# Four attentions in steps of four heads, and a ternary MLP turned token-major, in an eight-core token tower

## The chip, the cores and the metric

The kernel runs on one Trainium2 chip. Each of its eight cores works on one batch element of its own with the same program; the cores share nothing but the memory that the weights are read from. The metric is the device time in microseconds of the slowest core, as the median of several runs.

## The reference

Every core takes one (256 tokens x 256 channels) activation `h` through nine layers, each added to a residual after a layer norm (the first has its own):

```python
h = tok_mixer(x)                                  # AFT-like mixer
h = h + attn_L0(ln(h))    # 16 heads of 16, mask: fenwick positions, all causal
h = h + ffn_L0(ln(h))     # ternary weights, gelu, layer norm over 1024, ternary weights
h = h + attn_L1(ln(h))    # 16 heads, full
h = h + ffn_L1(ln(h))     # channel mixer
h = h + attn_L2(ln(h))    # 16 heads, causal, relative bias
h = h + ffn_L2(ln(h))     # expert choice, 16 experts and a shared one
h = h + attn_L3(ln(h))    # 16 heads, full, latent keys and values, decay
h = h + ffn_L3(ln(h))     # attention experts

# L2: logits = (q k^T + q rel_key[clip(j - i + 511)]) / 4, causal
# L3: latent = (x W_k + x W_v) W_down;  k = latent W_up_k;  v = latent W_up_v
#     logits = (q k^T / 16) * exp(-0.01 |i - j|)
# L0 ffn: y = W_proj3 @ (ln(gelu(W_fc3 @ x)) * w + b)
```

## The kernel before

Each layer is a stage of its own: a block of five engine programs that starts when all engines have left the block before it, the DMA issues of SP included. The stages in order are tok, a0, f0, a1, f1, a2, moe, a3, f3; in the profile's names an "a" in front (a_ps, a_xT) is an attention stage and an "f" an MLP stage. There is no planner; every engine's order is the order in which its program is written. Each stage begins with `Norm`: statistics on DVE (L144 to L154), a square root on ACT (L139), eight warming matmuls on PE (`keep_clock`, L172) and four transposes (L164).

- **a0, a2 and a3** use `attention`. q and k are split into a high and a low fp32r part, and selecting matmuls (L555) stack the parts of two heads into 96 rows (`Stacks`), so that one fp32r matmul of 96 rows (L576) gives full precision. A step `u` is two heads; there are 8 steps.
- a0 is `kind="mask"`: row-wise scores with the mask added by a matmul of `sel_identr` and `maskr` (L575), row maxima on DVE (L929), maxima turned into two more rows of the stack (L587, L951), key-wise scores (L602) with mask matmuls (L606), exponentials on ACT (L816), values (L650). DVE and POOL also round the ternary weights of f0 in this stage (`aside`, L1391 to L1395 and L1405, L1406).
- a2 is `kind="bias"`: the products with the relative keys (L616) are copied out, written to DRAM and read back with a skew as bias, in 16 writes (L483) and 16 reads (L489) of 256 or 128 KB; scores plus bias and row minima come from one DVE instruction per tile (L942), exponentials (L826), transposes of the weights on PE (L635), their copies on ACT and DVE (L837, L961), values (L650).
- a3 is `kind="mult"`: the same, with a matrix of decays in place of the bias. `w_sum` is made on POOL, then kv, latent, k and v are projected in turn (L517, L523, L529, L532).
- **a1** uses `quad_attention`: q and k of one quad of heads lie in four bands of 32 rows (16 real rows and zeros or the maxima), in plain fp32. A step `n` is four heads; there are 4 steps: `scores` (L1108), `maxima` (L1268), `turn_maxima` (L1120), `add_rows` (L1274), `key_scores` (L1130), exponentials (L1227), `values` (L1144), then `turn` (L1154), `normalize`, `turn_back` (L1160), `project_out` (L1166). `turn_maxima(0)` waits for v to be read, since both use bank 4.
- **f0**, `ternary_mlp`, works feature-major: 8 chunks of up products (L1475), gelu, a square on DVE (L1536), sums over the features with matmuls of ones (L1485), the weighted copies high and low (L1513, L1539) and the down products (L1492); the constants of the second layer norm come from 16 matmuls each on 128 equal columns (L1464).
- **SP** issues all the loads. In tok it issues those of tok, f0, a0, f1, moe, f3 and the first six blocks of the ring of expert weights (L2301, L2305).

## Time and profile before

| | |
|---|---|
| runs | 419.7, 423.13, 430.02 us; median 423.13 |
| profiled execution | 419.53 us |
| spans of its cores | 403.7 to 417.7 us, core 2 the longest |
| busy on core 2 | PE 347.4, PEld 267.7, DVE 201.9, ACT 172.9, POOL 82.8 us |
| DMA | 53.57 MB, 27,899 packets |

The span of the slowest core ends 1.8 us short of the execution's own time. PE is matmul, PEld the loading of its weights, which overlaps it. The page's chain of waits is followed back only through the last stage, since each stage starts at a barrier that all engines reach.

### The profile page before, as it was taken

How to read it: one execution, taken by the hardware profiler on the slowest of the kernel's cores; microseconds unless marked ns; L12 is line 12 of the kernel's file. 1: busy time of each engine (PE TensorE's matmuls, PEld its weight loads, DVE VectorE, ACT ScalarE, POOL GpSimd, SP SyncE). 2: the span in 40 equal slices, each digit the busy share in tenths (PEclk: the TensorE clock that was granted, in tenths of full speed). 3: DMA queues.
4: the chain of work that ended last, by engine and by line, in shares of the span. 5: the costliest groups of instructions: out<-in, count | busy, mean ns of one | idle time of the engine just before them, and what ended most of it. 6: DMA issues, size and time to landing. Idle time of an engine off the chain costs nothing. (4 is left out here: it accounts for less than half of the span.)

```text
span 417.7 us, 6423 instructions; the slowest of 8 cores (403.7 to 417.7 us)
## 1 busy us (share of the span) xinstructions
PE 347.4 (83%) x2251; PEld 267.7 (64%) x2251; DVE 201.9 (48%) x542; ACT 172.9 (41%) x347; POOL 82.8 (20%) x78
## 2 busy tenths in 40 slices
PE   7763899888897888987998988987498987499995
PEld 7353798667574466877875763334477657499883
DVE  1453943244565435545455550010328846975447
ACT  4431453445154541533773311121348946445042
POOL 0603950001020000100000000000300005599624
PEclk9966999999998888777688778889599999989999
DMA  7999960006062012079600699999991000000000
GB/s 151 298 205 334 333 222 1 2 4 124 2 128 43 2 47 104 1 179 258 170 2 0 198 326 345 337 339 164 338 368 71 2 2 0 0 2 1 2 0 25
DMA packets 27899, 53.57 MB, mean 128 GB/s; under 512 B 4346, under 2 KB 21051, under 8 KB 25052
## 3 DMA queue, kind: packets, MB, share of 16 engines
q1 hardware_dynamic: 27868, 53.17, 43.5%
q8 instruction: 18, 0.29, 0.3%
q14 instruction: 13, 0.11, 0.1%
HBM read 49.75 MB, written 3.41 MB: 127 GB/s over the span
## 5 line engine op out<-in xcount | busy, mean ns | idle before, releaser
L1004 POOL MEMSET a_v<- 128x1024 f32 x3 | 2.9, 951 | 194.8 <-POOLq L93 194.8
L2024 PE MATMUL f_ps<-f_w,f_x 128*128 128x384 f32 x192 | 35.1, 343 | 7.0 <-DVE f_acc L2188 5.4
L2024 PEld LDWEIGHTS f_ps<-f_w,f_x 128*128 128x128 f32 x192 | 34.5, 194 | 7.5 <-issue 7.5
L2242 POOL TENSOR_TENSOR f_w<-ring,f_w 128x768 fp32r<-128x768 f32 x16 | 28.9, 1840 | 52.2 <-ACT f_w L2073 45.8
L172 PE MATMUL a_ps<-ident_load_ident 128*128 128x128 f32 x88 | 16.3, 355 | 17.5 <-PEq L93 17.5
L172 PEld LDWEIGHTS a_ps<-ident_load_ident 128*128 128x128 f32 x88 | 15.3, 266 | 18.7 <-issue 18.7
L2191 DVE SCALAR_TENSOR_TENSOR f_acc<-f_ps,f_rw,f_acc 128x384 f32<-128x384 f32 x30 | 18.1, 617 | 9.8 <-PE f_ps L2024 9.7
L635 PE MATMUL a_ps<-ident_load_ident,a_space 128*128 128x128 f32 x112 | 17.6, 301 | 3.3 <-ACT a_space L826 2.6
L575 PE MATMUL a_ps<-a_maskr,sel_identr 128*128 128x128 f32 (+1 forms) x64 | 18.5, 319 | 2.0 <-ACT stacks_k L808 1.5
L1787 PE MATMUL moe_ps<-ring,moe_xg 128*32 128x512 f32 x128 | 17.6, 700 | 1.1 <-ACT moe_back L1852 1.1
L576 PE MATMUL a_ps<-stacks_k,stacks_q 96*128 96x128 f32 (+1 forms) x64 | 17.9, 300 | 0.0
L172 PE MATMUL f_ps<-ident_load_ident 128*128 128x128 f32 x128 | 17.2, 286 | 0.8 <-PEq L93 0.8
L1918 DVE TENSOR_TENSOR moe_shT<-moe_sact,moe_ps 128x512 f32<-128x512 f32 x4 | 2.7, 687 | 31.1 <-PE moe_ps L1796 15.8
L635 PEld LDWEIGHTS a_ps<-ident_load_ident,a_space 128*128 128x128 f32 x112 | 14.0, 154 | 4.8 <-issue 2.2
L650 PE MATMUL a_ps<-a_space,a_v 128*32 128x256 f32 (+1 forms) x128 | 16.9, 389 | 0.0
L172 PEld LDWEIGHTS f_ps<-ident_load_ident 128*128 128x128 f32 x128 | 16.0, 200 | 1.3 <-issue 1.2
L131 ACT ACT_TABLE_LOAD x6 | 7.7, 1283 | 21.5 <-PEq L93 21.5
L575 PEld LDWEIGHTS a_ps<-a_maskr,sel_identr 128*128 128x128 f32 x64 | 13.7, 214 | 3.9 <-ACT stacks_k L808 2.1
L826 ACT ACTIVATE a_space<-a_bias,a_nmax 128x128 f32<-128x128 f32 (+1 forms) x32 | 11.9, 443 | 6.6 <-DMA a_rel<-a_space 4.7
L2086 ACT ACTIVATE f_w<-ring 128x768 fp32r<-128x768 f32 x14 | 11.3, 837 | 7.7 <-PE f_ps L2024 7.7
L942 DVE CUSTOM_DVE_ANT_0 a_bias<-a_ps,a_bias 128x128 f32<-128x128 f32 (+1 forms) x32 | 9.5, 353 | 9.8 <-PE a_ps L576 5.6
L576 PEld LDWEIGHTS a_ps<-stacks_k,stacks_q 96*128 96x128 f32 x64 | 13.8, 216 | 0.0
(403 smaller groups left out, 806.5 us busy)
## 6 DMA issues: line engine op xcount, KB each, us to landing
ring<-in_ring SPq DMA_DIRECT2D x22, 1024.0 KB, 15.3
ring<-in_ring SPq DMA_DIRECT2D x22, 512.0 KB, 13.8
a_rel<-a_space SPq DMA_DIRECT2D x8, 256.0 KB, 6.0
a_bias<-a_rel SPq DMA_DIRECT2D x8, 256.0 KB, 7.1
ring<-in_f_wfcT SPq DMA_DIRECT2D x1, 1024.0 KB, 12.4
f_f_wprojT<-in_f_wprojT SPq DMA_DIRECT2D x1, 1024.0 KB, 13.9
a_rel<-a_space SPq DMA_DIRECT2D x8, 128.0 KB, 4.7
a_bias<-a_rel SPq DMA_DIRECT2D x8, 128.0 KB, 5.8
```

The lines of the kernel that those rows point to most:

```text
L172: nc.tensor.matmul(bank[:, 0:P], ident[:, :], ident[:, :], start=True, stop=True)
L575: nc.tensor.matmul(to, identr[:, :], maskr[:, s, 0:width[s]], start=True, stop=False)
L576: last = nc.tensor.matmul(to, qstack[0:ROWS, u, s * P:(s + 1) * P], kstack[0:ROWS, u, j, 0:width[s]], start=not masked, stop=True)
L635: last = nc.tensor.transpose(ps[:, T_BANKS[(HU * u + j) % len(T_BANKS)], to:to + P], pr[:, u % SLOTS, j, off[s] + k * P:off[s] + (k + 1) * ...
L650: last = nc.tensor.matmul(ps[32 * r:32 * r + 32, O_BANK, first_q[k]:S], v[:, k, HU * u + j, :], prT[:, u % SLOTS, j, koff[k]:koff[k] + S - ...
L826: last = nc.scalar.activation(pr[:, u % SLOTS, j, c], z[:, u % z.shape[1], j, c], ACT.Exp, bias=nmax[:, u, j, s:s + 1], scale=-rest if kin ...
L942: last = nc.vector.tensor_tensor_reduce(z[:, u % z.shape[1], j, c], ps[:, bank + j, c], m, sign, start, op0, op1, nmax[:, u, j, s:s + 1])
L1787: last = nc.tensor.matmul(ps[CAP * j:CAP * (j + 1), bank + n, :], xg[:, k, e, :], ring.weights(1 + e)[n][:, k, :], start=(k == 0), stop=(k ...
L2024: last = nc.tensor.matmul(ps[:, n % RING, 0:QKV], x_parts[a][:, k, s * P:(s + 1) * P], w_parts[b][:, e % SLOTS, k, :], start=(k + i == 0), ...
L2086: nc.scalar.activation(w_parts[0][:, e % SLOTS, :, :], wqkv(e), ACT.Copy).then_inc(w_high, 1)
L2191: last = nc.vector.scalar_tensor_tensor(acc[:, s, :], y, rw[:, s, e:e + 1], acc[:, s, :], ALU.mult, ALU.add)
L2242: nc.gpsimd.tensor_tensor(w_parts[1][:, e % SLOTS, :, :], wqkv(e), w_parts[0][:, e % SLOTS, :, :].bitcast(F32), ALU.subtract)\
```

## The change

`attention`, `selectors` and `Stacks` go. a0 uses `quad_attention`, which gets a causal and a masked form and takes the rounding aside; a2 and a3 use a new `row_attention` with four heads per step. In all attention stages the bias of the output is added to `h` in place (on POOL, after the normalised copy is made) instead of to a copy `hb`. `quad_attention` takes bank 5 for v, so that `turn_maxima(0)` no longer waits for v, and `key_scores(0)` does instead. `ternary_mlp` becomes token-major. a0, a2 and a3 load one more vector, `bvT` (256 single values, as a1 has it).

```diff
 # quad_attention, scores of a quad; key_scores has 12 such mask matmuls of 128 columns
+                if masked:
+                    for r in range(R):
+                        for s in range(TS):
+                            nc.tensor.matmul(ps[:, r, off[s]:off[s] + width[s]], half.identr[:, :], maskr[:, s, 0:width[s]],
+                                             start=(s == 0), stop=False, skip_group_check=True)
                 for s in range(TS):
                     for r in range(R):
-                        last = nc.tensor.matmul(ps[:, r, s * S:(s + 1) * S], q[rows(r), n, s * P:(s + 1) * P], k[rows(r), n, :],
+                        last = nc.tensor.matmul(ps[:, r, off[s]:off[s] + width[s]], q[rows(r), n, s * P:(s + 1) * P], k[rows(r), n, 0:width[s]],
...
+            if aside is not None:
+                aside.round_on_dve(dve, 0)        # ahead of the copies of k
...
             for n in range(QUADS):
                 maxima(n)
                 add_rows(n)
+                if n == 0 and aside is not None:
+                    aside.round_on_dve(dve, 1)
```

```diff
 # row_attention (new), a2: one write and one read of 768 KB per quad, rows of 6 KB
+                for step in range(QUADS + 1):
+                    if step < QUADS:
+                        sp.wait_ge(rel_act, step + 1)
+                        sp.wait_ge(rel_dve, step + 1)
+                        sp.dma_start(flat(step, 0, R * W), rel_out[:, step, :, :].rearrange("p r c -> p (r c)")).then_inc(rel_sent[step], 16)
+                    if step >= 1:
+                        sp.wait_ge(rel_sent[step - 1], 16)
+                        sp.dma_start(z[:, step - 1, :, :].rearrange("p r c -> p (r c)"), flat(step - 1, P - 1, R * W - 1)).then_inc(bias_in[step - 1], 16)
 # PE, both kinds
+            for n in range(QUADS):
+                if n + 1 < QUADS:
+                    scores(n + 1)
+                else:
+                    turn(0)
+                    turn(1)
+                transpose_weights(n)
+                if n >= 1:
+                    values(n - 1)
 # ACT, both kinds
+            for n in range(QUADS):
+                exp(n, 0)
+                exp(n, 1)
+                if n >= 1:
+                    copy_weights(n - 1, 2)
+                exp(n, 2)
+                exp(n, 3)
+                copy_weights(n, 0)
+                if n >= 1:
+                    copy_o(n - 1)
 # a3: (W_k + W_v) turned and summed by 8 matmuls, then times W_down, so that one product gives the latent rows
+                for m in range(KD):
+                    for c in range(KD):
+                        for i, t in enumerate("kv"):
+                            last = nc.tensor.matmul(ps[:, LAT_BANKS[0], m * D + c * P:m * D + (c + 1) * P], w[f"{name}_w{t}"][:, c, m * P:(m + 1) * P],
+                                                    ident[:, :], start=(i == 0), stop=(i == 1))
 # a3, ACT: the square root of the norm stands behind the copy of that sum
+                norm.load_table()
+                act.wait_ge(sum_done, 1)
+                nc.scalar.activation(sumT[:, :, :], halves(ps[:, LAT_BANKS[0], :]), ACT.Copy).then_inc(sum_read, 1)
+                norm.std_on_act(act)
```

In a3 POOL also negates the maxima, four short instructions of 4 values in pairs of heads, and a quad's weights, exponentials and z share one buffer of two slots.

```diff
 # ternary_mlp, PE
-            for f in range(KF):
-                for k in range(KD):
-                    for part in range(2):
-                        last = nc.tensor.matmul(ps[:, f // 2, (f % 2) * S:(f % 2 + 1) * S], fc3[:, k, f * P:(f + 1) * P], xT[part][:, k, :],
-                for row, t in zip(SUM_ROWS, (gT[:, k, :], g2T(k, 1)[:, 0, :])):
-                    last = nc.tensor.matmul(ps[row:row + 32, SUM_BANK, 0:S], ones[:, 0:32], t,
+                for k in range(KD):
+                    for part in range(2):
+                        last = nc.tensor.matmul(ps[:, 2 * half + s, :], xT[part][:, k, s * P:(s + 1) * P], fc3[:, k, half * HALF:(half + 1) * HALF],
+                for s in range(TS):
+                    last = nc.tensor.transpose(ps[:, T_BANKS[k], s * P:(s + 1) * P], g[:, s, k * P:(k + 1) * P], ident[:, :])
 # DVE: sums of a token by statistics over its own row
-                nc.vector.tensor_tensor(g2T(2 * n, 2), gT[:, to, :], gT[:, to, :], ALU.mult).then_inc(g2_ready, 1)
+                return nc.vector.bn_stats(stats[:, s, half, :], g[:, s, half * HALF:(half + 1) * HALF])
```

The constants of f0 now come from 8 matmuls with 4 columns of weights (`rows_done`) and two with a 4-row picking matrix.

## Rows read from the trace of the kernel before

**Rows 1.** Spans and granted clock: core, us, mean granted TensorE clock.
```profile
core 2: 417.7 us, clock 0.877
```

**Rows 2.** Core 2 by stage: length; busy PE, PEld, DVE, ACT, POOL; clock, DMA, GB/s.
```profile
0.00:38.00 38.00, 22.43 (x71) 16.87 (x71) 12.67 (x36) 13.85 (x24) 6.94 (x21) 0.86 0.91 237
38.00:90.20 52.20, 46.95 (x358) 39.01 (x358) 26.52 (x49) 20.66 (x44) 19.24 (x11) 0.97 0.40 136
90.20:114.90 24.70, 21.43 (x161) 16.51 (x161) 12.75 (x32) 10.99 (x23) 1.66 (x1) 1.00 0.27 55
114.90:152.30 37.40, 30.35 (x271) 20.49 (x271) 17.98 (x36) 16.73 (x35) 2.72 (x5) 0.86 0.24 48
...
166.30:227.50 61.20, 55.40 (x328) 44.94 (x329) 30.76 (x109) 30.94 (x69) 2.29 (x3) 0.74 0.41 104
227.50:298.20 70.70, 56.74 (x385) 32.23 (x383) 17.53 (x48) 14.66 (x28) 0.08 (x1) 0.78 0.92 280
298.20:345.30 47.10, 43.30 (x282) 32.31 (x282) 29.05 (x109) 30.39 (x68) 3.47 (x4) 0.94 0.36 132
```

**Rows 3.** The same columns on core 7, its stages a1 and a2.
```profile
115.50:150.30 34.80, 27.32 (x271) 18.83 (x271) 17.85 (x34) 16.64 (x35) 2.73 (x5) 1.00 0.20 52
...
163.20:215.80 52.60, 44.43 (x328) 35.59 (x329) 30.61 (x108) 30.50 (x69) 2.28 (x3) 1.00 0.43 121
```

**Rows 4.** Core 2 in order of time, end of tok: start, us, what, idle before.
```profile
16.93 0.78 SPq L63 DMA_DIRECT2D a_a_bqk<-in_a_bqk  x1
...
35.37 2.17 SPq L2305 DMA_DIRECT2D ring<-in_ring  x1
...
37.99 0.75 DVE L144 BATCH_NORM_STATS2 a_ln_stats<-h 128x6 f32<-128x256 f32 x2 [5.91 <-PEq L93]
```

**Rows 5.** Core 7 in order of time, a1's steps of four heads.
```profile
126.68 0.20 PEld L1120 LDWEIGHTS a_ps<-ident_load_ident,a_nmax 128*128 128x128 f32 x2 [1.15 <-issue]
...
131.04 0.74 PEld L1108 LDWEIGHTS a_ps<-a_k,a_q 32*128 32x128 f32 x16 [0.17 <-issue]
...
131.80 0.85 PEld L1130 LDWEIGHTS a_ps<-a_q,a_k 32*128 32x128 f32 x16
...
132.26 2.36 DVE L1268 TENSOR_REDUCE a_nmax<-a_ps 128x4 f32<-128x1024 f32 x2 [0.68 <-PE a_ps L1108]
...
134.67 0.20 PEld L1120 LDWEIGHTS a_ps<-ident_load_ident,a_nmax 128*128 128x128 f32 x2 [0.45 <-DVE a_nmax L1268]
...
139.23 1.08 ACT L1227 ACTIVATE a_prT<-a_ps 128x512 f32<-128x512 f32 x2
...
141.53 0.59 PEld L1144 LDWEIGHTS a_ps<-a_prT,a_v 128*32 128x32 f32 x16 [0.33 <-issue]
```

**Rows 6.** Core 2, a0: two masked score loads in order of time.
```profile
62.31 0.19 PEld L575 LDWEIGHTS a_ps<-a_maskr,sel_identr 128*128 128x128 f32 x1
...
62.42 0.19 PEld L576 LDWEIGHTS a_ps<-stacks_k,stacks_q 96*128 96x128 f32 x1
```

**Rows 7.** Core 2, a0 grouped: operation xcount, busy us, mean ns, idle before.
```profile
L1406 DVE SCALAR_TENSOR_TENSOR ternary_proj<-f_f_wprojT,ternary_limit,ternary_low 128x1024 fp32r<-128x1024 f32 x2 | 3.3, 1652 | 0.1
...
L1405 DVE TENSOR_SCALAR ternary_low<-f_f_wprojT,ternary_limit 128x1024 f32<-128x1024 f32 x2 | 2.9, 1431 | 0.0
```

**Rows 8.** Core 2, f0 in order of time: down products of two chunks, one apart.
```profile
107.19 0.54 PEld L1492 LDWEIGHTS f_ps<-ternary_proj,f_gw 128*128 128x128 f32 x4 [0.41 <-issue]
...
108.41 0.54 PEld L1492 LDWEIGHTS f_ps<-ternary_proj,f_gw 128*128 128x128 f32 x4 [0.41 <-issue]
```

**Rows 9.** Core 2, a2: the reductions with bias; min/median/max ns, first and last start.
```profile
L942 DVE CUSTOM_DVE_ANT_0 a_bias<-a_ps,a_bias x32: 277/354/421, 193.6 to 215.3; 128x128 f32<-128x128 f32 x16, 128x256 f32<-128x256 f32 x16
```

**Rows 10.** Core 2, a2: issues of the large bias reads, KB, us to landing.
```profile
a_bias<-a_rel SPq DMA_DIRECT2D x8, 256.0 KB, 7.1
```

**Rows 11.** Core 2, a3: the reductions with decay, columns as in rows 9.
```profile
L942 DVE CUSTOM_DVE_ANT_0 a_z<-a_ps,a_a_matrix x32: 410/419/425, 316.5 to 333.6; 128x256 f32<-128x256 f32 x32
```

**Rows 12.** Core 2, a3 grouped, columns as in rows 7: the exponentials.
```profile
L826 ACT ACTIVATE a_space<-a_z,a_nmax 128x256 f32<-128x256 f32 x32 | 13.5, 496 | 0.0
```

More of the change, by code:

```diff
@@ L176, in halves, with tok_mixer @@
     return bank.rearrange("p (k t) -> p k t", k=2)
-def tok_mixer(nc, dram, w, h, ident, one, loads, sel_program, stacks, ternary, half):
+def tok_mixer(nc, dram, w, h, ident, one, loads, ternary, half):
     F, H = 64, 4
@@ L1033, in on_dve, with quad_attention @@
         last.then_inc(self.ready, 1)
-def quad_attention(nc, w, h, ident, one, half, name, scale, loads=()):
+def quad_attention(nc, w, h, ident, one, half, name, scale, causal=False, masked=False, loads=(), aside=None):
     QUADS, R = 4, 4
-    W = 2 * S
-    X_BANKS, Q_BANKS, K_BANKS, V_BANK, ROWS_BANK, O_BANK, KEYS = (0, 1), (4, 6), (5, 7), 4, 4, 1, 4
+    width = [P, S] if causal else [S, S]
+    off = [0, width[0]]
+    W = width[0] + width[1]
+    first_q = [P * c if causal else 0 for c in range(TS)]
+    koff = [0, S]
+    X_BANKS, Q_BANKS, K_BANKS, V_BANK, ROWS_BANK, O_BANK, KEYS = (0, 1), (4, 6), (5, 7), 5, 4, 1, 4
     TURN_BANKS, NT_BANKS, Y_BANKS = (0, 2, 3, 2), (0, 3), (4, 5)
@@ L1493, in _ @@
                                                 start=(k + part == 0), stop=(k + part == KF))
-            last.then_inc(y_done, 1)
-            pe.wait_ge(sums_read, 1)
-            for s in range(TS):
-                last = nc.tensor.transpose(ps[:, T_BANK, s * 64:(s + 1) * 64], sums[64:P, s * P:(s + 1) * P], ident[64:P, 64:P])
-            last.then_inc(turned, 1)
-            keep_clock(nc, ps[:, 1, :], ident, 5)
+                    if k == KF - 1:
+                        last.then_inc(y_done, 1)
+            ternary.wait(pe)
+            for k in range(KF):
+                last = nc.tensor.matmul(ps[0:4, R_BANK, 0:D], ternary.lnwb[:, k, :], proj3[:, k, :], start=(k == 0), stop=(k == KF - 1))
+            last.then_inc(rows_done, 1)
+            norm.on_pe(pe, [ps[:, X_BANK, :]], ident, xt_done)
+            pe.wait_ge(rows_read, 1)
+            for n in range(2):
+                last = nc.tensor.matmul(ps[:, C_BANK, n * D:(n + 1) * D], ternary.pick[0:4, n:n + 1].broadcast_to([4, P]), rows[:, :],
+                                        start=True, stop=True)
+            last.then_inc(c_done, 1)
+            pe.wait_ge(x_ready, 1)
+            up(0, 0)
+            up(0, 1)
+            up(1, 0)
+            turn(0)
+            turn(1)
+            turn(2)
+            up(1, 1)
+            turn(3)
+            turn(4)
+            turn(5)
+            for k in range(KF):
+                down(k)
+                if k in (1, 2):
+                    turn(k + 5)
         @block.scalar
@@ new lines, in _ @@
+            sums(0, 0)
+            sums(0, 1)
+            sums(1, 0)
+            low(0)
+            low(1)
+            ch.link(sums(1, 1))
+            for s in range(TS):
+                last = nc.vector.bn_aggr(mv[:, s, :], stats[:, s, :, :])
+            ch.link(last)
+            nc.vector.tensor_scalar(mean[:, :], mv[:, :, 0], -1.0, None, ALU.mult)
+            nc.vector.tensor_scalar(var[:, :], mv[:, :, 1], EPS, None, ALU.add).then_inc(var_ready, 1)
+            for k in range(2, KF):
+                low(k)
@@ L1555, in _ @@
+            dve.wait_ge(c_read, 2)
+            for s in range(TS):
+                dve.wait_ge(y_done, s + 1)
+                last = nc.vector.scalar_tensor_tensor(y1[:, s, :], c[:, :], mean[:, s:s + 1], ps[:, Y_BANK + s, 0:D], ALU.mult, ALU.add)
             ch.link(last)
```

1224 lines of the change are left out of this document (498 added, 726 removed).

## The prediction

> **What bounds the kernel now.** I read the spans first [rows 1], then the busy time by stage [rows 2], since no engine works across a stage's barrier: the page's 83% of PE is an average over nine stages and says nothing on what one change is worth. The stages that the change touches are a0 (52.2 us), f0 (24.7), a1 (37.4), a2 (61.2) and a3 (47.1), 222.6 of 417.7 us. In a0 and a3 PE is busy for 90% of the stage at a clock of 0.97 and 0.94, so matmul work bounds them. a1 is the best witness: it already has four heads in 32-row bands, and on core 7 at clock 1.00 it takes 34.8 us against 52.2 for a0 [rows 2, 3]. Two stages are bounded by transfers: moe has its DMA engines 92% busy over 70.7 us [rows 2], and tok ends when SP has issued its last load at 37.5 us, after DVE had idled for 5.9 us [rows 4]. Of these neither gets shorter by a faster attention; the ring's remaining weights can only start in moe, so I move that stage whole.
>
> **The change part by part**, on core 2 at the times of its stages.
>
> *tok.* Three small programs (selectors on POOL, ones on ACT) leave, all under the loads: nothing. One load of 256 single values joins SP's list ahead of the late ring loads. The nearest row is a_a_bqk with 0.78 us of issue, the loads that queue at the end take up to 2.17 [rows 4]. I take +1.0, from 0.4 to 2.2.
>
> *a0.* Take a1's step on core 7 [rows 5]: the weight loads of 16 score records are 0.74 us, of the key scores 0.85 (0.70 once narrowed to 384 columns), of the values 0.59; DVE needs 2.36 us for the maxima, and the step is 134.67 - 130.68, which is 4.0 us, DVE and the scores in turn. Causal width takes the maxima down by a quarter to 1.85. But the mask now needs 8 matmuls ahead of the scores and 12 ahead of the key scores. A 128-row load comes every 0.11 us [rows 6], so 8 cost 0.9 and 12 cost 1.35 us. Each passage from bands to 128 rows or back leaves PE 0.17 to 0.45 us without issue [rows 5]; there are five in a step in place of three. Per step: 0.9 + 0.17 + 0.65 for scores, 0.33 + 1.35 + 0.17 + 0.7 for keys, 0.33 + 0.55 for values, 0.45 + 0.2 for the turned maxima, 5.8 us, with completions 6.0. So a0 becomes PE-bound at 6.0 us a step: three steps cost 3 x (6.0 - 4.1), 5.7 us over a1, and the last key scores 1.5 more. The rounding on DVE, 1.43 + 1.65 us twice [rows 7], stands once ahead of the copies of k, which had been waiting for the projection, and moves the first scores by 1.8 us, and once between two maxima, where PE has 2.3 us of masks and keys to do; with the first masks I book 2.7 us in all. From 34.8 - 0.8 (below) + 2.7 + 5.7 + 1.5, less 0.6 for narrower exponentials: 43.3, a gain of 8.9. Bounds: 12 if the masks hide under DVE, 5 if each passage costs as much as the largest gap.
>
> The Trainium skill, "TensorEngine Tiling (Array Packing)", section Key Properties, says that a change of tiling mode drains the engine. That speaks against this change, and the gaps ahead of L1144 and L1120 [rows 5] agree. By the rule a masked step drains five times where a stacked one drained twice; without it the passages, some 1.6 us of the 6.0, would go.
>
> *a1.* `turn_maxima(0)` stood 1.15 us without issue, for v [rows 5]; after it the reading of v lies beside scores(1). That is worth 0.8 us (up to 1.1, or nothing if the key scores then wait for v). The copy hb costs nothing either way, POOL idles.
>
> *f0.* One chunk takes 1.22 us of PE, 8 of them [rows 8], of which the four down loads are 0.54 and the rest is sums and two passages. Token-major, the sums go to DVE statistics (four of 128x512) and each chunk needs two transposes, 0.23 us, and 0.5 of down products. The end is then set by ACT and DVE: eight high and eight low parts at about 0.45 us each. Walking the order: first gelu at +6.1 us, last gelu at +10.8, last low part at +15, last down product +15.6, two sums and two scalings +18. With the barrier 19.4, so -5.3 (3 to 7).
>
> *a2.* The norm gains 0.9 us since POOL no longer adds hb beside it. The first reduction stands at +27.3 on core 2 [rows 9]; stacks, 8 relative products and 12 selecting matmuls lie ahead of it. Afterwards: relative products until +10, k and v until +14.7, scores(0) at +16.8. The bias of quad 0 is one write and one read of 768 KB. A read of 256 KB took 7.1 us in a crowd [rows 10]; moe moves 280 GB/s [rows 2], by which 768 KB are 2.8 us of bytes; I take 4.8 us for a way, between the two. The first write can go at +8, so the first bias is there at +18, the last, eighth transfer at +31, where the fourth reduction wants it at +31: close, 1.5 us booked. A step is then ACT: eight exponentials, two copies and a copy of o that waits for the values, 5.3 to 5.9 us, against 6.0 per four heads of PE now. I get 48 us at full clock where core 7 has 52.6 [rows 3]. On core 2 the clock of 0.74 costs 61.2/52.6; with ACT as bound about half of that stays, 53. Gain 8.2 (2 if the bias is late, 13 if the clock is granted).
>
> *a3.* The reductions start at +18.3 now [rows 11] and take 17.1 us for 8 pairs. The new front is shorter by the stacks, but the root of the norm waits for the sum of weights on ACT, made by 16 cold records on PE, and costs 2.3 us. First reduction at +12.5. Steps are ACT's: eight exponentials of 0.42 (group mean 0.50 with overlap [rows 12]), two copies 0.57, o 0.38 and 1.0 of waiting for the values, 5.9 against 5.1 now. So 5.8 gained in front, 2 lost in the steps: 43.0, gain 4.1 (1.5 to 6).
>
> f1, moe and the last stage: nothing.
>
> **Sum.** 1.0 - 8.9 - 5.3 - 0.8 - 8.2 - 4.1 = -26.3, on the profiled execution 419.5 - 26.3 = 393.2. The median of the runs is 1.0086 times that execution, so 397 us.
>
> **Rivals.**
> (1) *The row stages wait.* Bias traffic late by a transfer per quad and a0's passages at their largest: a0 gains 5, a2 2, a3 1.5, with f0 and a1 as above: -13.6, 409 us. For it: the load of z in order behind a write in SP's program. Against: rows of 6 KB and half the passages of data through ACT.
> (2) *More than booked.* Masks hidden (12), a2 at full clock on all cores (13), a3 6, f0 7, less 1: -38, 385 us. For it: core 7 ran a1 and a2 at 1.00. Against: core 2 did not.
> (3) *Slower: the clock.* Bands leave PE idle more often, and the chip grants 1.2 GHz for longer. The place is a2 and moe: core 2's a2 at 0.74 is 8.6 us longer than core 7's at 1.00 [rows 2, 3]. If a0, a1, a2, a3 and moe each paid 8.6, the 43 us would exceed the gain: 440 us. It decides from the fourth such stage. Against it: a1, which has just this form, was granted 1.00 on core 7.
> (4) *The bands do not run side by side.* Then 16 records would take four times 0.74 us; a1 excludes it for the same instruction, the 128-row masks between are new. At 2.2 us more for each of 20 groups (8 in a0, 8 in a2, 4 in a3), +44 less 26: 441 us.
>
> **How the numbers follow.** Chances: the forecast 0.60, (1) 0.16, (2) 0.17, (3) 0.04, (4) 0.03. The forecast's own range is 390 to 404; to leave out no more than 2 in 10 it reaches toward both neighbours, 387 to 408. 2% (8.5 us, about what a measurement of this kernel can tell) lies at 414.7: faster takes the forecast, (1) and (2), less a little of (1)'s tail, 0.92; same 0.04; slower 0.04.
>
> **What the changed profile would show.** a0 between 41 and 46 us, its steps 6 us apart with PE having no wait on the maxima; rounding visible between the first two maxima. f0 below 20.5 with DVE's last low part at +15. a2's first reduction at +18 and DVE waiting for a read no more than 2 us. a3's first reduction at +12.5, ACT waiting for values once per step. moe as long as now, its DMA above 90% busy. The forecast is wrong if the masks' 128-row matmuls cost more than 0.11 us beside bands, if the bias of quad 1 lands later than +24, or if the slowest core is one whose clock fell in stages where it was full.

## The result, and the profile after

The changed kernel takes 401.19 us (median of 4 runs, 399.13 to 403.85) against 422.16 us for the kernel before on the same chip. The ratio is 0.954, with a 95% interval of 0.940 to 0.968; it is taken over the executions in which both halves of the chip took about equally long (two of the four after, three of the four before), since in the others one half is slower whatever the kernel. The forecast was 397 us, with 387 to 408 as its range. The time fell in that range, but not all of the steps behind it held, and their errors have opposite signs: on the slowest core a3, the last stage and tok came out 8, 6 and 5 us too long, and a0, f0, a1, f1 and a2 together 9 us shorter than forecast.

The profiled execution took 403.85 us. Cores 2 to 7 show, from about 220 to 237 us of their spans on and for some 150 to 160 us, a granted clock that stands at 0.81, between the two levels of 1.2 GHz (0.50 in these rows) and 2.4 GHz (1.00), and cores 0 and 1 never do; cores 2 and 3 before had the same from 124 to 286 us, from a1 into moe. It is called the stretch at 0.81 below. First the spans of the profile after: core, us, mean granted clock [rows 1].

```profile
core 0: 374.7 us, clock 0.913
...
core 4: 401.8 us, clock 0.846
```

Core 4 by stage, the columns of [rows 2]: length; busy PE, PEld, DVE, ACT, POOL; clock, DMA, GB/s.

```profile
0.00:43.80 43.80, 21.79 (x70) 15.71 (x70) 12.79 (x36) 10.00 (x21) 1.45 (x5) 0.72 0.84 213
43.80:85.40 41.60, 36.05 (x350) 28.66 (x350) 20.61 (x39) 14.73 (x35) 20.26 (x14) 0.96 0.46 164
85.40:102.80 17.40, 14.25 (x97) 12.03 (x97) 12.14 (x33) 11.05 (x23) 0.00 (x0) 1.00 0.26 77
102.80:136.70 33.90, 27.19 (x271) 18.96 (x271) 17.91 (x36) 16.64 (x35) 2.71 (x5) 1.00 0.18 55
...
149.20:201.50 52.30, 41.13 (x345) 29.16 (x346) 25.50 (x102) 26.46 (x62) 2.89 (x6) 0.87 0.35 121
201.50:272.50 71.00, 53.18 (x384) 28.74 (x382) 17.41 (x47) 14.60 (x28) 0.00 (x0) 0.83 0.83 278
272.50:323.80 51.30, 41.82 (x260) 27.21 (x260) 24.44 (x97) 26.60 (x61) 4.71 (x14) 0.71 0.30 122
323.80:401.80 78.00, 67.59 (x339) 64.05 (x339) 45.88 (x111) 29.92 (x55) 46.30 (x34) 0.81 0.01 4
```

The same for a3 and the last stage of core 0, whose clock stands at 0.50 or 1.00 and never at 0.81:

```profile
252.80:301.40 48.60, 38.30 (x260) 25.59 (x260) 24.29 (x97) 26.43 (x61) 4.72 (x14) 0.81 0.39 134
301.40:374.70 73.30, 61.25 (x339) 57.50 (x339) 46.00 (x111) 29.91 (x55) 46.33 (x34) 0.93 0.01 4
```

Two things are to be seen. The code of the last stage is unchanged: the same 339 matmuls take 73.3 us on core 0 and 78.0 on core 4, and only the clock column differs. And a3 takes 48.6 us on core 0 too, where the forecast was 43.0 and the stage took 46.9 on core 4 before. That loss does not come from the stretch at 0.81, but it has a part of the clock too: a3's granted clock is 0.81 on core 0 as the mean of 0.50 and 1.00, where it was 0.93 to 1.00 on the eight cores before. Stage by stage, forecast and slowest core (core 2 before, core 4 after):

| stage | before | forecast | after, core 4 | after, other cores |
|---|---|---|---|---|
| tok | 38.0 | 39.0 | 43.8 | 33.7 to 41.0 |
| a0 | 52.2 | 43.3 | 41.6 | 41.5 to 41.6 |
| f0 | 24.7 | 19.4 | 17.4 | 17.3 to 18.9 |
| a1 | 37.4 | 36.6 | 33.9 | 33.8 to 34.8 |
| f1 | 14.0 | 14.0 | 12.5 | 12.5 to 13.4 |
| a2 | 61.2 | 53.0 | 52.3 | 47.7 to 52.0 |
| moe | 70.7 | 70.7 | 71.0 | 62.0 to 71.0 |
| a3 | 47.1 | 43.0 | 51.3 | 48.6 to 52.8 |
| last | 72.4 | 72.4 | 78.0 | 73.3 to 79.5 |

Core 4 in a0, in order of time (start, us, what, idle before), one step of PE and DVE's rounding in it [rows 5 to 7]:

```profile
57.22 1.17 PE L433 MATMUL a_ps<-a_maskr,half_identr 128*128 128x128 f32 x8
58.31 0.94 PE L437 MATMUL a_ps<-a_k,a_q 32*128 32x128 f32 x16
59.18 1.55 PE L465 MATMUL a_ps<-half_identr,a_maskr 128*128 128x128 f32 x12
60.66 0.94 PE L469 MATMUL a_ps<-a_q,a_k 32*128 32x256 f32 x16
62.30 0.41 PE L449 MATMUL a_ps<-ident_load_ident,a_nmax 128*128 128x128 f32 x2 [0.70 <-ACT a_prT L569]
...
57.84 0.77 DVE L1204 TENSOR_SCALAR ternary_low<-f_f_wprojT,ternary_limit 128x1024 f32<-128x1024 f32 x1
58.65 1.28 DVE L1205 SCALAR_TENSOR_TENSOR ternary_proj<-f_f_wprojT,ternary_limit,ternary_low 128x1024 fp32r<-128x1024 f32 x1
59.97 1.82 DVE L616 TENSOR_REDUCE a_nmax<-a_ps 128x4 f32<-128x512 f32 x2
```

PE goes from line to line, as forecast, but for 0.70 us ahead of the turned maxima; the steps are 5.22, 5.27 and 5.76 us (from the turned maxima at 57.08, 62.30, 67.57 and 73.33) and not 6.0. The scores of quad 1 are ready at 59.25 and their maxima start at 59.97: the second rounding costs 0.7 us, since the masks and scores of quad 1 hide the rest.

Core 4 in f0, whose stage starts at 85.4: DVE's last low parts [rows 8 were the chunks before].

```profile
96.78 2.52 DVE L1356 SCALAR_TENSOR_TENSOR f_gw<-f_ps,f_f_lnwb,f_gw 128x256 fp32r<-128x256 f32 x6
```

The last low part ends at 99.30, which is +13.9 us, where +15 was forecast.

Core 4 in a2, whose stage starts at 149.2: the reductions (min/median/max ns, first and last start) [rows 9]; then, in order of time, PE's scores of quad 0 and the first reduction, with what ended DVE's idle time before it.

```profile
L1066 DVE CUSTOM_DVE_ANT_0 a_z<-a_ps,a_z x32: 285/356/422, 167.8 to 185.1; 128x128 f32<-128x128 f32 x16, 128x256 f32<-128x256 f32 x16
...
165.08 0.94 PE L826 MATMUL a_ps<-a_k,a_q 32*128 32x128 f32 x16
...
167.84 0.29 DVE L1066 CUSTOM_DVE_ANT_0 a_z<-a_ps,a_z 128x128 f32<-128x128 f32 x1 [6.28 <-DMA a_z<-a_rel]
```

The first reduction stands at +18.6 us (forecast +18). DVE idles 6.3 us before it, but that is not all a wait for the read: the scores of quad 0, which it needs as well, end at 166.0, +16.8 as forecast, and only the last 1.8 us are the read's.

Core 0 in a3, in order of time: ScalarE, with DVE's first reduction and PE's latent product [rows 11, 12].

```profile
256.55 0.60 ACT L944 ACTIVATE a_sumT<-a_ps 128x512 f32<-128x512 f32 x1 [2.33 <-PE a_ps L757]
257.05 0.20 ACT L146 ACTIVATE a_ln_std<-a_ln_std 128x2 f32<-128x2 f32 x1
259.21 0.28 ACT L947 ACTIVATE a_down<-a_ps 128x128 f32<-128x128 f32 x1 [1.97 <-PE a_ps L763]
259.50 1.28 ACT L950 ACT_TABLE_LOAD   x1
...
260.91 0.36 ACT L952 ACTIVATE a_xT<-a_ps 128x256 f32<-128x256 f32 x1
261.37 1.94 PE L909 MATMUL a_ps<-a_xT,a_down 128*64 128x256 f32 x4 [1.35 <-issue]
...
267.94 0.42 DVE L1066 CUSTOM_DVE_ANT_0 a_z<-a_ps,a_a_matrix 128x256 f32<-128x256 f32 x1
...
280.38 0.38 ACT L1001 ACTIVATE a_q<-a_ps 128x256 f32<-128x256 f32 x1 [1.84 <-PE a_ps L864]
...
287.89 0.38 ACT L1001 ACTIVATE a_q<-a_ps 128x256 f32<-128x256 f32 x1 [2.99 <-PE a_ps L864]
...
294.26 0.38 ACT L1001 ACTIVATE a_q<-a_ps 128x256 f32<-128x256 f32 x1 [1.84 <-PE a_ps L864]
```

Two chains show. In front, at a granted clock of 0.50 up to +12.0 us, the table for the exponentials stands behind the copy of `down`, and the copy of xT behind the table, so the latent product starts at +8.6 us and the first reduction at +15.2 (forecast +12.5). In the steps, ScalarE waits for the values three times, 6.7 us together; the 2.99 is the 1.84 of the others with the clock at 0.50 from +32.5 to +35.9 us.

### The profile page after: what moved, and what is told of

Same layout as the page of the kernel before. It is cut to its first block and busy times, and to the rows that moved or that the text cites. A ratio compares the mean times of both kernels' runs of the same rounds, so it can differ in the third digit from the quotient of the medians.

```text
span 401.8 us, 6076 instructions; the slowest of 8 cores (374.7 to 401.8 us)
## 1 busy us (share of the span) xinstructions
PE 313.2 (78%) x2173; PEld 233.2 (58%) x2173; DVE 183.8 (46%) x515; ACT 154.8 (39%) x322; POOL 78.3 (19%) x78
## 5 line engine op out<-in xcount | busy, mean ns | idle before, releaser
L1837 PE MATMUL f_ps<-f_w,f_x 128*128 128x384 f32 x192 | 40.5, 382 | 3.8 <-DVE f_acc L2001 3.8
L986 ACT ACTIVATE a_z<-a_z,a_nmax 128x128 f32<-128x128 f32 (+1 forms) x64 | 25.2, 470 | 4.9 <-DVE a_nmax L1066 4.8
L2004 DVE SCALAR_TENSOR_TENSOR f_acc<-f_ps,f_rw,f_acc 128x384 f32<-128x384 f32 x30 | 18.1, 617 | 14.3 <-PE f_ps L1837 14.3
L850 PE MATMUL a_ps<-ident_load_ident,a_z 128*128 128x128 f32 x112 | 20.4, 327 | 5.0 <-ACT a_prT L997 2.5
L569 ACT ACTIVATE a_prT<-a_ps 128x384 f32<-128x384 f32 (+1 forms) x32 | 15.4, 545 | 20.0 <-PE a_ps L469 20.0
L1600 PE MATMUL moe_ps<-ring,moe_xg 128*32 128x512 f32 x128 | 18.9, 746 | 4.0 <-DMA ring<-in_ring 2.9
L850 PEld LDWEIGHTS a_ps<-ident_load_ident,a_z 128*128 128x128 f32 x112 | 14.9, 165 | 11.4 <-ACT a_z L986 9.1
L182 PE MATMUL a_ps<-ident_load_ident 128*128 128x128 f32 x66 | 10.1, 310 | 14.4 <-PEq L100 14.4
L1731 DVE TENSOR_TENSOR moe_shT<-moe_sact,moe_ps 128x512 f32<-128x512 f32 x4 | 2.8, 688 | 33.8 <-PE moe_ps L1609 20.1
L182 PEld LDWEIGHTS a_ps<-ident_load_ident 128*128 128x128 f32 x66 | 9.3, 223 | 15.2 <-issue 15.2
L1066 DVE CUSTOM_DVE_ANT_0 a_z<-a_ps,a_z 128x128 f32<-128x128 f32 (+1 forms) x32 | 9.2, 354 | 12.8 <-PE a_ps L826 6.5
L1066 DVE CUSTOM_DVE_ANT_0 a_z<-a_ps,a_a_matrix 128x256 f32<-128x256 f32 x32 | 11.3, 420 | 4.6 <-PE a_ps L826 4.6
L826 PE MATMUL a_ps<-a_k,a_q 32*128 32x256 f32 (+1 forms) x128 | 11.2, 478 | 1.4 <-DVE a_nmax L1066 1.3
```

The costliest lines, as they stand in the source:

```text
L182: nc.tensor.matmul(bank[:, 0:P], ident[:, :], ident[:, :], start=True, stop=True)
L569: nc.scalar.activation(prT[:, n % 2, r, :], ps[:, KEYS + r, 0:W], ACT.Exp, scale=scale).then_inc(exp_done, 1)
L826: last = nc.tensor.matmul(ps[:, r, off[s]:off[s] + width[s]], q[rows(r), n, s * P:(s + 1) * P], k[rows(r), n, 0:width[s]], start=latent, s ...
L850: last = nc.tensor.transpose(ps[:, T_BANKS[i % len(T_BANKS)], to:to + P], z_of(n)[:, r, off[s] + c * P:off[s] + (c + 1) * P], ident[:, :])
L986: last = nc.scalar.activation(z_of(n)[:, r, c], z_of(n)[:, r, c], ACT.Exp, bias=nmax[:, n, r, s:s + 1], scale=-1.0 if relative else 1.0)
L1066: last = nc.vector.tensor_tensor_reduce(z_of(n)[:, r, c], ps[:, r, c], other, *how, nmax[:, n, r, s:s + 1])
```

## The experiments

Nearly every stage number below is of a core without the stretch at 0.81, unless said. On nearly all such cores a0 is 41.5 to 41.7 us; 3.4 us at 0.50 make a1 34.8 us in place of 33.9 and f0 18.9 in place of 17.4. A3 is read as front (to its first reduction) + reductions (first to last start) + tail. The first four kernels ran on one chip, where the kernel before took 422.15 us, the others on another, where it took 424.61 and, in the last call, 427.16.

**The changed kernel again.** No edit.

> The changed kernel once more, unaltered. Its first profile shows a granted clock of 0.81 on cores 2 to 7 from about 214 to 232 us of their spans on, for the rest of the span, and 1.00 on cores 0 and 1; the last stage takes 77.9 to 79.5 us at 0.81 and 73.3 at 1.00. Theory (the level of 0.81 belongs to what this kernel does): again on five or more of the eight cores, starting no earlier than the last third of a2, time 399 to 404 us. Rival (it falls on an execution by chance): on two cores or none in this profile, a3 48.6 us and the last stage 73.3 on nearly all of them, time near 390, the span of core 1.

Measured: 401.39 us (median of 6 runs, 396.8 to 409.3). In its profile the clock of 0.81 appears on cores 0 and 1 from about 228 us of their spans and on cores 2 and 3 from about 318 us; cores 4 to 7 have none, with the last stage at 72.4 to 73.9 us where cores 0 and 1 have 79.6. Neither expectation held as written: four cores, not five, and the time still 401. What follows is that the stretch falls on cores in pairs, at a place that changes from one execution to the next, and adds 5 to 7 us to the last stage. A3 took 47.4 to 51.9 us on cores 4 to 7, so its length does not come from the 0.81. It follows the other level: the two cores at 47.4 stood 16 us of a3 at 0.50, the one at 51.9 24 us (mean clocks 0.83 and 0.77). Before, a3 had 7 us or less at 0.50 on every core.

**The a3 of before in the changed kernel.**

```diff
-        row_attention(nc, w, h, ident, one, half, "a3", 1.0 / 16.0, "mult")
+        stacks = Stacks(nc, stack_space, ctx, "a3_stacks")
+        attention(nc, w, h, ident, one, sel, "a3", 1.0 / 16.0, kind="mult", latent=True, stacks=stacks)
```

> The a3 of before in the changed kernel, all else as changed. Theory A (a3's bands cost both in a3 and, by leaving the matmul engine slow, in the last stage): a3 46.9 to 48.2 us in place of 48.6 to 52.8, last stage back at 73.5, time 5 to 8 us under the changed kernel on the same chip. Theory B (a3 alone is a wash and the clock of 0.81 comes from what ran before it): a3 about 1 us shorter than the band form at the same clock, last stage still 78 to 79 on cores with 0.81, time within 2 us of the changed kernel. My forecast of the prediction would have it 4 us slower.

Measured: 403.34 us (6 runs, 395.5 to 421.1), against 401.39: the difference is less than the spread, and the stages have to decide. Its core 4 in a3, then the reductions there:

```profile
255.30:302.30 47.00, 43.17 (x282) 32.11 (x282) 29.11 (x110) 30.47 (x68) 3.49 (x4) 0.95 0.39 126
```
```profile
L2786 DVE CUSTOM_DVE_ANT_0 a_z<-a_ps,a_a_matrix x32: 410/419/426, 273.4 to 290.6; 128x256 f32<-128x256 f32 x32
```

The old a3 is 47.0 and 46.6 us on the two cores without 0.81, 0.4 to 5.3 us less than the band form, and 52.3 to 53.0 us on six cores with it, where the band form takes 49.4 to 52.8. The last stage of the six is 75.4 to 78.8 with the old a3 ahead of it. So theory B, with a loss for a3 that grows with its time at 0.50 (3 and 5 us with the old a3 on the two cores, 14 to 24 with bands), and a3's change does not bring the clock of the last stage. The sections say where. Old: front 18.1, reductions 17.2, tail 11.7. Bands (core 0 above): 15.2, 16.0, 17.5. The front gains 2.9 and the reductions 1.2, and the tail gives back 5.8.

**ScalarE copies the values later**, in a2 and a3.

```diff
                 if n >= 1:
                     copy_weights(n - 1, 2)
+                if n >= 2:
+                    copy_o(n - 2)
                 exp(n, 2)
                 exp(n, 3)
                 copy_weights(n, 0)
-                if n >= 1:
-                    copy_o(n - 1)
+            copy_o(QUADS - 2)
```

> ScalarE copies the values of quad n-2 after the second exponential pair of quad n, instead of those of n-1 at the end of the step, in a2 and a3. Now it waits for them 1.84, 2.99 and 1.84 us in a3 and three times 1.52 us in a2. Theory (this wait sets the step): 3 to 5 us less in a3 and 2 to 4 in a2, 5 to 8 us in all. Rival (the transposes and their copies set the step, the wait only moves to the next exponential or copy): under 1.5 us in each stage.

Measured: 392.69 us (4 runs), ratio to the kernel before 0.917 (0.905 to 0.928). A3 is 43.1 to 44.0 us on the cores that never show 0.81 (core 3 below: front 14.1, reductions 16.1, tail 12.9), and 43.9 and 45.7 on the two whose stretch had ended before a3; a2 is 45.4 to 47.8 in place of 47.9 to 52.2.

```profile
L1071 DVE CUSTOM_DVE_ANT_0 a_z<-a_ps,a_a_matrix x32: 419/419/427, 268.3 to 284.4; 128x256 f32<-128x256 f32 x32
```

The theory held. Two of the three waits are gone and the last stays, 1.84 us. The tail is 12.9 us in place of 17.5 on core 0 of the changed kernel, 4.6 less; where the changed kernel's tail ran at 1.00 (cores 2, 5 and 7 of its second profile) it was 16.4, so 3.5 us are the waits themselves and 1.1 is time at 0.50, which came into seven of its ten tails without 0.81 and here into none. PE does the values of quad n-1 after the transposes of quad n, whose last tile waits for ScalarE's own copy of a bank; with the copy of the values right behind, ScalarE waited for work that waited for ScalarE. The same profile shows the 0.81 on cores 0 and 1 from about 50 to 208 us, while cores 2 and 3 have none; the windows of core 0, then of core 2:

```profile
50.00:100.00 50.00, 45.02 (x373) 35.34 (x371) 22.05 (x49) 20.66 (x45) 8.58 (x6) 0.80 0.24 75
...
50.00:100.00 50.00, 42.49 (x409) 33.79 (x406) 26.59 (x60) 21.62 (x48) 12.56 (x11) 1.00 0.32 110
```

**a3's front reordered.**

```diff
 # ACT
-                norm.load_table()
+                norm.on_act(act)
+                nc.scalar.activation(warm[:, :], one[:, 0:1], ACT.Exp)
                 act.wait_ge(sum_done, 1)
                 ... sumT ...
-                norm.std_on_act(act)
-                ... down ...
-            nc.scalar.activation(warm[:, :], one[:, 0:1], ACT.Exp)
                 ... xT ...
+                ... down ...
 # PE: norm.turn_on_pe moved from behind the product with W_down to ahead of it
```

> a3's front reordered: square root of the norm and the exponential's table ahead of the copy of the sum of weights on ScalarE; the turned rows of x ahead of the product with W_down on the matmul engine. Now the first reduction of a3 stands at +15.1 us on a core at full clock and +17.0 on core 4, against 12.5 forecast. Theory (the serial front costs it): 2.0 to 3.0 us earlier. Rival (the matmuls of the front run at the low clock of 0.50 and set it themselves): under 1.2 us earlier.

Measured: 396.89 us (5 runs), ratio 0.934 (0.922 to 0.947). Its core 5 in a3, where the stage starts at 258.98:

```profile
263.24 0.38 ACT L950 ACTIVATE a_xT<-a_ps 128x256 f32<-128x256 f32 x1
264.54 0.28 ACT L953 ACTIVATE a_down<-a_ps 128x128 f32<-128x128 f32 x1 [0.92 <-PE a_ps L764]
```
```profile
L1067 DVE CUSTOM_DVE_ANT_0 a_z<-a_ps,a_a_matrix x32: 419/420/426, 269.9 to 286.4; 128x256 f32<-128x256 f32 x32
```

The first reduction is at +10.9 us in place of +15.2: 4.3 us, more than the 2 to 3 expected, and better than the 12.5 of the forecast. But not all of it is the order. The fronts (to the first reduction) of core 0 of the changed kernel, of core 5 here and of core 3 here; the last but two column is the clock:

```profile
252.80:267.90 15.10, 13.07 (x59) 9.56 (x59) 4.98 (x13) 5.53 (x11) 2.93 (x6) 0.60 1.00 339
259.00:269.90 10.90, 10.19 (x59) 7.85 (x60) 4.99 (x13) 5.67 (x11) 2.93 (x6) 0.84 0.98 314
254.80:270.90 16.10, 15.64 (x59) 10.99 (x60) 5.08 (x14) 5.80 (x11) 2.93 (x6) 0.50 1.00 333
```

The same reordered program takes 10.9 us at 0.84 and 16.1 at 0.50. At 0.50 throughout the changed kernel has its first reduction at +17.8 (core 2 of its first profile); at 0.72 to 0.75 it has it at +13.9 and +14.3, and the reordered front at +11.7. So at a like clock the order is worth 1.7 to 2.6 us, and the rest of the 4.3 is clock. The rival had its share. On the cores without 0.81 in a3 most reordered fronts, here and in the next kernel, are granted more (0.67 to 0.86, and 0.50 twice) than those of the changed kernel (0.59 to 0.75), so the clock seems to follow from the order, but that is argued and not shown. On its three best cores a3 is 43.2 to 43.9 us; cores 3, 4 and 7, whose mean clock in a3 was 0.76 to 0.86, took 47.2 to 49.3.

**Both together.**

> The late copy of the values (a2, a3) and the reordered front of a3 together. Alone, on cores without the stretch at 0.81, the first took a3 from 47.4 to 51.9 us down to 43.2 to 44.0 and a2 from 47.9 to 52.2 down to 45.4 to 47.8; the second took a3 to 43.2 to 49.3. Theory (two separate causes, front and steps): a3 40 to 42 us at its best, time 385 to 390. Rival (both remove the same wait, or the clock at the front sets the rest): a3 43 again, time as with the late copy alone, 392.

Measured: a3 39.2 to 40.3 us on five cores (core 4 below: front 11.7, reductions 15.6, tail 12.9) and 44.8 on a sixth, whose clock fell to 0.78; a2 45.2 to 47.4. The time of this call was 395.27 us (6 runs, 385.6 to 405.1).

```profile
L1072 DVE CUSTOM_DVE_ANT_0 a_z<-a_ps,a_a_matrix x32: 419/420/426, 264.3 to 279.9; 128x256 f32<-128x256 f32 x32
```

In a3 the two gains add, 4.3 and 4.6 us of 48.7: front and steps are two places, each with its share of the clock. The sixth core, at 44.8, had its whole front at 0.50, first reduction at +16.1. The expected time of 385 to 390 did not come: two of the six runs lie in it.

**Matmuls on the identity in the gaps of a3's front.**

```diff
                 last.then_inc(sum_done, 1)
+                keep_clock(nc, ps[:, V_BANK, :], ident, 2)      # 2 more behind the turned x, 4 behind down,
                                                                 # 2 ahead of k, 8 where scores(1) waits
```

> As the kernel with both changes, with 18 matmuls on the identity put in the gaps of a3's front (2 behind the sum, 2 behind the turned x, 4 behind the product with W_down, 2 ahead of k, 8 where the scores of quad 1 wait for the maxima). The rows show a3's front at 0.50 for 11 us and again 0.50 for 3 to 4 us in its first transposes. Theory (idle in the front of a3 brings the low clock back inside a3): granted clock of a3 above 0.90 on every core without the 0.81 stretch, and a3 1 to 4 us shorter where it was below. Rival (the level at a3's start comes from moe's idle end, and the added matmuls run at that level in the way of others): a3 the same or up to 1 us longer.

Measured: 393.18 us (5 runs). The two cores without 0.81 have a clock of 0.96 in a3, as the theory wanted, and a3 of 40.9 and 40.8 us, 0.5 to 1.7 longer than the 39.2 to 40.3 of the kernel without the additions, four of whose five cores had 0.90 to 0.92 and the one at 39.2 had 0.96. The first reduction is at +11.9 and +12.1, against +10.6 to +11.7 without. The half of the theory on the clock held: after the first 3.3 us of a3 neither core shows 0.50 again, where three of the five had it again (for 3.4 us, from +13.5 to +15.0 on). The half on the time did not: at a like 0.96 the added work costs 1.6 us, more than the clock gives. On cores at 0.81 a3 was 44.1 to 46.0, as in the kernel without (43.9, 46.5).

**a2's writes from ScalarE's queue.**

```diff
 # ACT, behind its copy of the relative products of quad n
+                    act.wait_ge(rel_act, n + 1)
+                    act.wait_ge(rel_dve, n + 1)
+                    act.dma_start(flat(n, 0, R * W), rel_out[:, n, :, :]...).then_inc(rel_sent[n], 16)
 # SP: only the reads are left
```

> As the kernel with both changes, with a2's four writes of the relative products issued by ScalarE's queue, the reads alone by SP's. Now VectorE waits for reads 3.5 and 4.9 us in a2, and SP issues read n-1 behind write n. Theory (the order of SP's program delays the reads): first reduction 1 to 2 us earlier and the second wait 2 to 4 us shorter, a2 2 to 3 us shorter. Rival (the DMA engines are full, 350 to 417 GB/s while these transfers run): first reduction earlier by at most 0.5 us, a2 within 1 us.

Measured: 394.89 us (4 runs); a2 48.0 to 51.7 us on the cores without 0.81 in that stage, in place of 45.2 to 47.4: both expectations missed; on most cores it is 3 to 4 us worse. Core 5, whose a2 starts at 140.0, then core 4 of the kernel with SP's order, start 139.5: reductions and DVE's idle time before them.

```profile
L1071 DVE CUSTOM_DVE_ANT_0 a_z<-a_ps,a_z x32: 284/356/423, 160.9 to 178.4; 128x128 f32<-128x128 f32 x16, 128x256 f32<-128x256 f32 x16
...
  DMA a_z<-a_rel: 8.2, 1
```
```profile
L1072 DVE CUSTOM_DVE_ANT_0 a_z<-a_ps,a_z x32: 284/355/422, 157.0 to 174.5; 128x128 f32<-128x128 f32 x16, 128x256 f32<-128x256 f32 x16
...
  DMA a_z<-a_rel: 5.1, 1
```

The first reduction went from +17.5 to +20.9 us. The four writes now leave within 3.7 us, and read 0, which everything waits for, shares the engines with writes 1 to 3. SP's order, in which writes 2 and 3 wait behind reads 0 and 1, is what brings the first bias early. The rival took full engines to make the order indifferent, and that was wrong. The second wait that the expectation names was for the most part none for a read: on core 4 in SP's order the read of quad 1 lands at +22.9 and the scores of quad 1 end at +23.5.

**a0's masks and scores interleaved.**

```diff
-                if masked:
-                    for r in range(R):
-                        for s in range(TS):
-                            ... mask matmul ...
                 for s in range(TS):
+                    if masked:
+                        for r in range(R):
+                            ... mask matmul ...
                     for r in range(R):
                         last = ... score matmul ...
 # key_scores likewise, by c
```

> The changed kernel with a0's masks split: the four masks of a row tile, then its scores, then the other tile's; the same for key scores. The same matmuls, with 4 more passages between 128 rows and bands in each of four steps, 16 in all. Theory of the prediction (a passage leaves the matmul engine 0.17 to 0.45 us without issue, and a0 is bound by it): a0 longer than 41.5 us by 16 x 0.17 to 0.45, 2.7 to 7.2 us. Rival (a passage costs nothing of its own; the gaps were waits for other engines): a0 longer by under 1 us.

Measured: 401.39 us (2 runs); a0 44.4 us on the three cores with the best clock there, in place of 41.5: +2.9 us for 16 passages, 0.18 each, the lower end of the theory's range. One step of its core 1:

```profile
54.25 0.41 PE L448 MATMUL a_ps<-ident_load_ident,a_nmax 128*128 128x128 f32 x2 [0.70 <-ACT a_prT L567]
54.42 0.64 PE L433 MATMUL a_ps<-a_maskr,half_identr 128*128 128x128 f32 x4
54.99 0.50 PE L436 MATMUL a_ps<-a_k,a_q 32*128 32x128 f32 x8
55.42 0.73 PE L433 MATMUL a_ps<-a_maskr,half_identr 128*128 128x256 f32 x4
56.08 0.71 PE L436 MATMUL a_ps<-a_k,a_q 32*128 32x256 f32 x8
...
60.22 0.44 PE L448 MATMUL a_ps<-ident_load_ident,a_nmax 128*128 128x128 f32 x2
```

The step is 5.97 us where the same step on that core of the changed kernel was 5.27: 0.70 for four passages. That also shows that PE sets a0's steps, since work added there comes out whole. The rule of the Trainium skill, "TensorEngine Tiling (Array Packing)", section Key Properties, that a change of tiling mode drains the engine, agrees with that; the runs put 0.18 us on it, so five passages in each of four steps are some 3.6 us of a0, as an estimate. The rows also give the price of a mask matmul: groups of 4 and 8 take 0.59 and 1.04 us from their start to that of the next (58.41 to 59.00 and 56.73 to 57.77; the lines between are left out above), and the group of 12 above took 1.48. That is 0.11 us for each and 0.15 for the passage.

**a0 without its masks.**

```diff
-        quad_attention(nc, w, h, ident, one, half, "a0", 0.25, causal=True, masked=True, aside=ternary)
+        quad_attention(nc, w, h, ident, one, half, "a0", 0.25, causal=True, aside=ternary)
```

> The changed kernel without the 20 mask matmuls of a step in a0 (scores 8, key scores 12); its attention there is only cut to whole tiles of 128 keys, so this part of the computation is left out. Theory of the prediction (masks and causal width make a0 bound by the matmul engine, 5.7 us over three steps and 1.5 in the last key scores): a0 6 to 8 us under 41.5, 33.5 to 35.5. Rival (masks hide in good part under VectorE's reductions, so the step is not set by the matmul engine alone): 2 to 5 us under.

Measured: 396.04 us (3 runs); a0 36.7 and 36.9 us on the two cores with the best clock (0.92, 0.91), which is 4.8 and 4.6 us less than 41.5: the rival's range. The clock at the start is not the reason: with the masks a0 is 41.5 to 41.7 us whether its 0.50 ends at +3.0 or at +6.2 us of the stage (one core in all had 41.0), and on core 5 here it ends at +6.0. Core 5's scores and maxima of quad 1:

```profile
51.22 0.94 PE L437 MATMUL a_ps<-a_k,a_q 32*128 32x128 f32 x16
...
54.09 1.82 DVE L616 TENSOR_REDUCE a_nmax<-a_ps 128x4 f32<-128x512 f32 x2
```

The scores of quad 1 end at 52.16 there and their maxima start at 54.09: without masks the rounding is in the open, 1.9 us in place of 0.7. So the masks cost some 6.0 us by themselves, as an estimate, and give 1.2 of it back by covering the rounding. The other four cores without 0.81 took 38.2 to 38.6 us, with 7 to 10 us more at 0.50 in the midst of a0, where the changed kernel and the reordered ones show 3.4 at most. PE now waits for the maxima (3.16 us for those of quad 1 on core 5); that the clock falls for this is argued and not shown.

**The two reorderings and the changed kernel, once more beside each other.**

> The kernel with the late copy of the values and the reordered front of a3, timed again beside the changed kernel on one chip. From the stage rows (a3 39.2 to 40.3 in place of 47.4 to 51.9 us, a2 45.2 to 47.4 in place of 47.9 to 52.2, all on cores without the 0.81 stretch): 9 to 12 us under the changed kernel. If what is gained in a2 and a3 is given back in moe, whose end is set by transfers: under 6 us.

> The changed kernel, unaltered, on the same chip as the kernel with both reorderings, for their difference: 398 to 403 us.

Measured: 393.35 us (7 runs, 388.7 to 395.3) and 404.34 us (6 runs, 394.7 to 411.9): 11.0 us, 2.7% under the changed kernel, as expected (9 to 12). The two profiled executions, 388.69 and 398.53, are 9.8 us apart. The unaltered kernel was 1.3 us above what was expected of it. In the profile of the first, a3 is 39.5 to 40.4 us on six cores and 42.1 and 42.9 on the two with 0.81 there; a2 is 45.3 to 47.8 on the six without 0.81 in it; moe is 64.6 to 67.7 on all cores, so nothing was given back in it. This version beats both kernels.

## Why the prediction was right, and where it was not

**The total** held, at 401.19 for 397 us, and part of that is luck. On core 4 the errors were +4.8 (tok), +0.3 (moe), +8.3 (a3) and +5.6 (last), and -1.7 (a0), -2.0 (f0), -2.7 (a1), -1.5 (f1) and -0.7 (a2); their sum is +10.4, and the profiled execution was 403.85 where 393.2 was forecast. So 19.0 us of misses one way stand against 8.6 the other way, and the median lies another 2.7 us under that execution, where the forecast put it 3.4 above.

**tok**, "+1.0": nothing says the one added load costs more. Core 4 had 43.8 us and its neighbour core 5 had 34.3, and before it was 34.1 and 40.5. The step failed because it took core 2's 38.0 as the stage's length; that length belongs to a core and an execution.

**a0**, 43.3 for 41.6: the mechanism held (PE-bound, masks ahead of both kinds of scores, passages). The steps were 16.3 us and not 18 for three. The term that was too large is the one around the turned maxima: 0.65 was booked, and the second step has 0.17 (62.30 to 62.47). The third has 0.66, since PE waits there for ScalarE's copy of o, and it is 5.76 us, the 5.8 of the sum. The 0.11 us of a mask matmul stood. The rounding, for which 2.7 was booked, cost 0.7 in the steps and about 0.3 in front, where the copy of k starts 0.3 us behind its projection. Steps and rounding are 3.4 us smaller than booked, and the rest of the stage 1.7 us longer. Taking the masks out and splitting them both moved the stage.

**f0**, 19.4 for 17.4: last low part at +13.9 for +15; what follows it took 3.5 us and not 4.4.

**a1**, -0.8 for 34.8 at full clock: 33.9 measured, as forecast. The rest of core 4's gain over core 2 before, 2.6 us, is clock. So are 1.1 us of f1's 1.5; the other 0.4 is there at full clock too (12.9 before on six cores, 12.5 after), "nothing" was forecast, and its cause stays open.

**a2**, 48 at full clock and 53 on the slowest: 47.7 and 47.8 us on the best cores, 52.3 on core 4, first reduction +18.6 for +18. This part was right in its mechanism as well. The first write goes at +8.1 (forecast +8), the scores of quad 0 end at +16.8, the read of quad 0 lands at +18.5, that of quad 1 at +23.8 (+24 was the limit) and the last at +30.2 (forecast +31). "DVE waiting for a read no more than 2 us" was 1.8 on core 4 and 2.6 at most, on core 6, if the wait for the scores is not counted. What was off is the way of one transfer, 3.9 to 11.1 us where 4.8 was taken; the ways overlap, so the landings came on time all the same. The step of 5.4 us from copy of o to copy of o on core 0 is in the forecast's 5.3 to 5.9.

**a3**, 43.0 for 51.3, and 48.6 on a core that never shows 0.81: this is the step that failed, in three terms. The first is the order in front. "First reduction at +12.5" was +15.2: the wait of the root behind the sum was booked (2.3, measured 2.7), but not that on the same engine the exponential's table and the copy of xT then stand behind `down` as well. With three instructions moved the first reduction came 1.7 to 2.6 us earlier at a like clock. The second is the clock in front, booked for the 16 records of the sum alone: the changed kernel's fronts were granted 0.59 to 0.75 on the cores without 0.81 in a3, and one program's first reduction moves from +10.9 to +16.1 us between 0.84 and 0.50. The third is the wait in the steps. "Steps are ACT's ... 1.0 of waiting for the values, 5.9" had the engine right and the wait wrong: 1.84, 2.99 and 1.84 us. It was priced as PE's time for the values; in fact PE's transposes ahead of them wait for a copy of ScalarE, so the wait holds a round trip. With the copy moved, the tail fell by 3.5 us at full clock. With the orders repaired, and the clock at 0.90 or more, a3 is 39.2 to 40.3 us, below the forecast. The sum had a slip as well: 5.8 gained less 2 lost is 3.8, where 4.1 was booked.

**moe**, "as long as now, its DMA above 90% busy": 71.0 us on core 4 for 70.7, at a DMA share of 0.83. Its length was right and the sign was not.

**The last stage**, "nothing": right for the code (73.3 us on cores 0 and 1, 72.4 before) and wrong for the time of core 4. The prediction named this: "if the slowest core is one whose clock fell in stages where it was full". The experiments tie it to no part of the change: it came with the old a3, with each reordering, and in a0 and a1 as well as at the end. Whether the changed kernel draws it more often than the one before stays open.

**The rivals.** Rival (1) was there in a2 by 1.8 us of waiting for the first read on core 4, far from its sum. Rival (3), the clock, was there twice, at a smaller price. As 0.81: against core 0, a3 and the last stage of core 4 are 2.7 and 4.7 us longer. And in its own form, 1.2 GHz for longer where PE idles, in a3: 14 to 24 us at 0.50 on the cores without 0.81 in that stage, and 7 or less before. It did not come in a1, a stage of bands from end to end, which took 33.8 to 34.8 us on every core. Rival (4) fell: 16 band records stay at 0.94 us beside masks of 128 rows.

## What to carry to other kernels

An engine's program order has a price that its busy time does not show: ask of each copy placed right behind the work it serves whether that work waits for a later copy of the same engine, and put it one step later. When instructions are placed ahead of a norm's root, count everything queued behind them, tables too. Read the granted clock of the same section before calling a gain the order's: of 4.3 us in front of a3 about half was clock. And price a stage on several cores: of the stages here some repeat to 0.1 us on every core and some differ by 9.
